# A two-block sequence kernel: heads outermost in a batch's layout, and loads, splits, adapters, end of block 0 and first pairs reordered

## Chip, cores and metric

The kernel runs on one core of a Trainium2 chip. The metric is the device time of one execution in microseconds, as the median of several runs. Everything is computed in fp32 quality: TensorE (PE) multiplies in the fp32r format, and each operand is split into a high and a low part, so that one product takes three matmuls (high x high, high x low, low x high; `split3`).

## The reference

The input x has shape (128 samples, 32, 512). "Heads" below are the 32 positions of the second axis. Cut to what is computed:

```python
# block 0: per head h a long convolution over the 512 columns (S4 kernel K[h]), masked by length
y  = causal_conv(x * mask, K) * mask + x * mask * D[h]          # K from exp(dt*A) sums, sines and exponentials
t  = y @ W_base.T + b_base                                     # 512 -> 512
g  = softmax(y @ W_gate.T) - sigmoid(y @ W_thr + b_thr) / 8     # 8 experts
w  = relu(g); w = w / sum(w)
x1 = x + t + 2 * einsum(y @ A_w.T (rank 16 per expert), w, B_w)
# block 1: per sample an adapter id picks A and B (rank 16)
z  = x1 @ base_weight.T + base_bias + (x1 @ A[id].T) @ B[id].T
a, b = z @ (gate_w * (gate_su @ gate_sv)).T, z @ (up_w * (up_su @ up_sv)).T     # 512 -> 1792
out = x1 + (silu(a) * b) @ (down_w * (down_su @ down_sv)).T                      # 1792 -> 512
```

## The kernel before

Features lie on the 128 partitions (512 = KD 4 blocks of 128). Each engine runs a queue of instructions written out by hand, with semaphores between them; nothing is reordered at run time. The engines are TensorE (PE), VectorE (DVE), ScalarE (ACT), GpSimd (POOL) and SyncE (SP). SP issues nearly all DMAs.

**Start.** SP loads small parameters, scales, the block 0 weights and x of the first batch. ACT, as its first work, issues the 14 loads of gate and up weights (L646 to L650). Then it makes the high parts of scales, ag and moeb (L651 to L655), and after those the sines of the phases in two halves (L657 to L663) and the exponential of the decays (L665). DVE reduces the phases, waits for the sines at L958, and makes the factors of the kernels. PE multiplies them out (L1340 to L1346), and the split kernels go through DRAM and come back as Toeplitz tiles, one for each head (`load_toep`).

**Block 0** has 32 steps s, one for each head; four heads make a batch b (8 batches). In step s PE runs, in this order: conv(s) (12 matmuls), mixture(s-6), lora_and_gates(s-1), each fourth step transpose_h, the scale matmuls of a gate/up or down tile in certain slots, and base(s-4). u_high(s+1) and y_high(s) on ACT and u_low(s+1), mask_y(s), make_x1(s-6), y_low(s) on DVE feed it. base(n) needs make_x1(n-2), since two PSUM banks alternate. xa (the input of a batch) and yt_r (its convolved output) have the head as the innermost index, so `head_of` takes one element in four:

```python
return v[:, :, :, j].rearrange("p k b -> p (k b)")            # v: [128, KD, 128 samples, 4 heads]
```

lora_and_gates(h) uses such a view of yt_r as weights, four pairs of matmuls of 276 and 138 columns. POOL makes combinations of gate and up weights (the products of block 1 are done in a seven-product scheme) and then gathers the adapters' A for the first group, 32 gathers on one semaphore a_in. at_high(0, u) on ACT and at_low(0, u) on DVE split them in slots s = 24, 26, 28, 30; the first waits for all 32.

**End of block 0.** PE: mixture(26), lora_and_gates(31), base(28), mixture(27), base(29), transpose_h(7), base(30), base(31), mixture(28) to (31), then lora_h(0, 0). base(30) and base(31) use the two banks of the scale tiles. DVE: xt_low of the first half, make_x1(26), expert weights of batch 7, make_x1(27), xt_low of the second half, the last x1 parts, hwt_low, four splits of proj, and then make_x1 of the last four with a split after each.

**Block 1** has four groups g of 32 samples. A unit is 8 samples. lora_h multiplies a unit's columns of x1 with A, project and lora_out fill z. `unit_cols` picks the unit's columns: before, 8 runs of 32 elements (8 samples x 4 heads). Then come 7 pairs of seven products each, in four double banks a to d, and the down projection. In pair p of a group DVE runs w_low(q+6), w_low(q+7), the sum u2, w_low(q+8), the sums u3 and c22, w_low(q+9) and so on. Product 5 (bank c) waits for u3_made, product 6 for c22_made.

## Time and profile before

| what | value |
|---|---|
| median of 3 runs | 1317.04 us (1315.14 to 1317.22) |
| profiled execution, its own time | 1317.83 us |
| its span, first to last instruction | 1316.0 us |
| mean granted PE clock | 0.987 of full speed |
| busy: PE, DVE, ACT, POOL | 1242.5, 849.5, 528.4, 219.7 us |
| DMA moved | 180.87 MB, mean 137 GB/s |

All durations come from the profiled execution. 1.83 us of its time lie outside the span. PE is named twice in the profile: PE is the matmul, PEld the load of its weights, which may overlap the matmul before it. Ends of matmuls are modelled, so distances between starts are safer than durations. A wait in brackets is the idle time of the engine just before the instruction, and what ended it.

### The profile page before, as it was taken

The page shows a single profiled execution, that of the slowest core. Times are in us where ns is not written, and L with a number is a line of the kernel's source. Part 1 is how long each engine was busy: PE and PEld are TensorE (multiplying, and loading weights), DVE is VectorE, ACT ScalarE, POOL GpSimd, SP SyncE. Part 2 cuts the span into 40 slices and gives each one's busy share as a digit, 9 for nine tenths or more (in the row PEclk, how much of TensorE's full clock was granted, in tenths as well). Part 3 has the DMA queues.
Part 4 walks back from the last instruction along what each step waited for, and adds up shares of the span by engine and source line. Part 5 has one row for each costly group of instructions (what it writes and reads, how often), then busy time and mean ns, then how long its engine had stood idle before and what let it go on. Part 6 is the DMA issues. An engine that isn't in the chain of part 4 may idle for free.

```text
span 1316.0 us, 15711 instructions
## 1 busy us (share of the span) xinstructions
PE 1242.5 (94%) x5832; PEld 1050.7 (80%) x5832; DVE 849.5 (65%) x1308; ACT 528.4 (40%) x875; POOL 219.7 (17%) x221
## 2 busy tenths in 40 slices
PE   0589999799999999999999999999999999999998
PEld 0579998697878888888888888878888887888886
DVE  8577776576377667645676765476766646666653
ACT  0444333233353335525433454344344535343442
POOL 5033336400110000532000025210000520000000
PEclk9889999899999999999999999999999999999999
DMA  9365777564332234631322455222326530323332
GB/s 301 109 218 183 243 243 235 187 193 169 107 122 92 82 111 155 222 120 38 106 97 81 133 172 176 78 91 96 104 80 200 190 107 25 113 92 108 112 124 85
DMA packets 99342, 180.87 MB, mean 137 GB/s; under 512 B 9282, under 2 KB 59586, under 8 KB 93507
## 3 DMA queue, kind: packets, MB, share of 16 engines
q1 hardware_dynamic: 86498, 164.13, 37.8%
q0 software_dynamic: 5376, 8.40, 2.0%
q10 hardware_dynamic: 7392, 7.34, 1.8%
q8 instruction: 47, 0.77, 0.2%
q14 instruction: 29, 0.23, 0.1%
HBM read 146.39 MB, written 33.46 MB: 137 GB/s over the span
## 4 chain that ended last, share of the span: by engine, by line
PE 86%; DVE 5%; POOL 2%; ACTq 2%; ACT 2%; issue 2%; DMA 1%; SPq 0%; POOLq 0%; DVEq 0%
PE bank_c L1327 20%; PE bank_a L1327 19%; PE bank_d L1327 19%; PE bank_b L1327 13%; PE ps_base L1327 6%; PE ps_conv L1327 3%; POOL a_first L602 2%; ACTq L649 2%; PE ps_ag L1369 2%; PE ps_ag L1371 1%; DVE w_r L887 0%; DVE z_r L887 0%; PE ps_scale L1407 0%; PE ps_scale L1327 0%; DVE u L1270 0%
## 5 line engine op out<-in xcount | busy, mean ns | idle before, releaser
L887 DVE TENSOR_TENSOR w_r<-raw,w_r 128x512 fp32r<-128x512 f32 x308 | 208.0, 686 | 36.5 <-ACT w_r L643 36.5
L643 ACT ACTIVATE w_r<-raw 128x512 fp32r<-128x512 f32 x308 | 183.6, 620 | 67.3 <-PE bank_b L1327 50.1
L602 POOL DMA_INDIRECT low_raw<-in_lora_a,ia_u x96 | 99.7, 1039 | 607.2 <-DVE at_r L887 510.9
L1327 PE MATMUL bank_c<-z_r,w_r 128*128 128x512 f32 x672 | 161.9, 390 | 6.4 <-DVE u L1270 6.4
L1327 PE MATMUL bank_a<-z_r,w_r 128*128 128x512 f32 x672 | 161.6, 389 | 1.2 <-ACT s L836 1.2
L1327 PE MATMUL bank_d<-z_r,w_r 128*128 128x512 f32 x672 | 161.4, 389 | 0.0
L1327 PEld LDWEIGHTS bank_c<-z_r,w_r 128*128 128x128 f32 x672 | 125.8, 188 | 34.0 <-issue 8.0
L1327 PEld LDWEIGHTS bank_a<-z_r,w_r 128*128 128x128 f32 x672 | 125.8, 188 | 27.5 <-issue 1.6
L1327 PEld LDWEIGHTS bank_d<-z_r,w_r 128*128 128x128 f32 x672 | 126.2, 188 | 26.2
L887 DVE TENSOR_TENSOR act_r<-act,act_r 128x512 fp32r<-128x512 f32 x112 | 77.1, 691 | 89.7 <-ACT act_r L643 89.6
L643 ACT ACTIVATE act_r<-act 128x512 fp32r<-128x512 f32 x112 | 70.0, 628 | 109.6 <-PE bank_b L1327 66.4
L1327 PE MATMUL ps_base<-yt_r,base_r 128*128 128x512 f32 x360 | 90.9, 402 | 8.5 <-DVE x1t L1043 8.5
L643 ACT ACTIVATE yt_r<-ym 128x512 fp32r<-128x512 f32 x32 | 36.4, 1137 | 127.7 <-DVE ym L1029 127.7
L1327 PEld LDWEIGHTS ps_base<-yt_r,base_r 128*128 128x128 f32 x360 | 67.8, 194 | 23.1 <-DVE x1t L1043 9.4
L1327 PE MATMUL bank_a<-act_r,w_r 128*128 128x512 f32 x336 | 85.2, 389 | 0.0
L1327 PE MATMUL bank_b<-act_r,w_r 128*128 128x512 f32 x336 | 85.2, 389 | 0.0
L1327 PE MATMUL bank_c<-act_r,w_r 128*128 128x512 f32 x336 | 85.2, 389 | 0.0
L1327 PE MATMUL bank_d<-act_r,w_r 128*128 128x512 f32 x336 | 85.2, 389 | 0.0
L1327 PE MATMUL bank_b<-z_r,w_r 128*128 128x512 f32 x336 | 80.7, 389 | 0.0
L887 DVE TENSOR_TENSOR z_r<-z,z_r 128x512 fp32r<-128x512 f32 x48 | 31.8, 690 | 66.2 <-ACT z_r L643 65.4
L1264 DVE TENSOR_TENSOR u<-s,bank_b 128x1024 f32<-128x1024 f32 x28 | 34.2, 1220 | 61.7 <-PE bank_b L1327 61.7
L1327 PEld LDWEIGHTS bank_a<-act_r,w_r 128*128 128x128 f32 x336 | 63.1, 188 | 13.1
(228 smaller groups left out, 1902.3 us busy)
## 6 DMA issues: line engine op xcount, KB each, us to landing
raw<-gate_up_scratch SPq DMA_DIRECT2D x28, 1024.0 KB, 5.1
raw<-gate_up_scratch SPq DMA_DIRECT2D x28, 768.0 KB, 4.4
toep<-kernel_scratch SPq DMA_DIRECT2D x32, 512.0 KB, 4.2
raw<-down_scratch SPq DMA_DIRECT2D x16, 1024.0 KB, 5.2
raw<-down_scratch SPq DMA_DIRECT2D x16, 768.0 KB, 4.6
xa<-in_x_t SPq DMA_DIRECT2D x8, 1024.0 KB, 8.3
x_scratch<-x1t SPq DMA_DIRECT2D x8, 1024.0 KB, 6.1
res<-x_scratch SPq DMA_DIRECT2D x8, 1024.0 KB, 6.6
```

What stands on the lines that cost most here:

```text
L602: pool.indirect_dma_start(dst, None, t["lora_a"], bass.IndirectOffsetOnAxis(ap=ia_u[:, sample:sample + 1], axis=0)).then_inc(a_in, 16)
L643: return act.activation(out, in_, ACT.Copy)
L649: act.dma_start(gu[m][:, :, cols], t[name].rearrange("(k p) i -> p k i", p=P)[:, :, cols]).then_inc(s_big, 16)
L887: return dve.tensor_tensor(out, whole, high_.bitcast(F32), ALU.subtract)
L1264: dve.tensor_tensor(u2[:], s1[:], BB[:], ALU.add).then_inc(u2_made, 1)
L1327: last = pe.matmul(out, wk[a], xk[b], start=start and n == 0, stop=stop and n == total - 1, skip_group_check=more)
L1369: pe.matmul(ps_ag[:, 0:2 * AGW], yt_r[b % 2][:, 0, k, :, j], ag_r[:, k].rearrange("p s n -> p (s n)"), start=k == 0, stop=False)
L1371: last = pe.matmul(ps_ag[:, 0:AGW], yt_r[b % 2][:, 1, k, :, j], ag_r[:, k, 0], start=False, stop=k == KD - 1)
```

## The change

Layout: xa, yt_r, and with them x in DRAM, the batch's columns in PSUM, hwt and x1, have the head outside the sample. A head is then 128 elements in a row, and a unit's columns are 32 runs of 8 elements instead of 8 runs of 32. x1t and the result keep their place per batch, with the head outside the 16 samples of a half group. make_x1 writes through a four-dimensional view (runs of 16).

Bias of block 0's base: no longer added in make_x1 but when x1 is split (ACT's Identity with bias, DVE's three-operand form) and at the last evacuation.

Order: SP issues the 14 gate and up loads, behind its other first loads. ACT makes sines and exponential first and the three high parts after them. DVE runs u_low(1) and the low parts of ag and moeb right behind u_low(0), ahead of the scales. The first group's gathers count on a semaphore for each unit, and the slots of at_high and at_low are 25, 26, 28, 30. At the end of block 0 PE runs base(30), base(31), base(28), mixture(27), transpose_h(7), base(29). DVE runs make_x1(29) ahead of the split of x1(28), and so on. In the first pair of each group w_low(q+6) to (q+8) come after c22.

The diff, cut to its core (left out: the input's and output's host layout, the slots' lines, the removed lines that return word for word elsewhere):

```diff
+AT_SLOTS = (25, 26, 28, 30)
...
-        xa = place("xa", [P, XSLOTS, KD, P, HB], F32, 57344)
+        xa = place("xa", [P, XSLOTS, KD, HB, P], F32, 57344)
...
-        yt_r = [place(f"yt_r{n}", [P, 2, KD, P, HB], F32R, o) for n, o in ((0, 106496), (1, 150848))]
+        yt_r = [place(f"yt_r{n}", [P, 2, KD, HB, P], F32R, o) for n, o in ((0, 106496), (1, 150848))]
...
+        a_first_in = [sem(f"first_adapter_a_in{n}") for n in range(UNITS)]
...
-            return v[:, :, :, j].rearrange("p k b -> p (k b)")
+            return v[:, :, j, :]
...
+        def by_block(v):
...
+            return v.rearrange("p (k b) -> p k b", b=P)
...
-            return v.rearrange("p (n b h) -> p n (b h)", b=HS, h=HB)[:, :, 8 * HB * (u % 2):8 * HB * (u % 2 + 1)]
...
+            for pr in range(PAIRS):
+                cols = slice(2 * P * pr, 2 * P * (pr + 1))
+                for m, name in enumerate(("gate_wt", "up_wt")):
+                    sp.dma_start(gu[m][:, :, cols], t[name].rearrange("(k p) i -> p k i", p=P)[:, :, cols]
+                                 ).then_inc(s_big, 16)
...
-            sp.wait_ge(xl_split, 6)
+            sp.wait_ge(xl_split, 2 * KD)
...
-                                            ).then_inc(a_in, 16)
+                                            ).then_inc(a_in if g else a_first_in[u], 16)
...
-                    act.dma_start(gu[m][:, :, cols], t[name].rearrange("(k p) i -> p k i", p=P)[:, :, cols]
-                                  ).then_inc(s_big, 16)
-            act.wait_ge(s_scl, 16)
-            high(scales_h[:], scales_raw[:]).then_inc(s_thi, 1)
-            act.wait_ge(s_w0, 48)
-            high(ag_r[:, :, 0], ag_raw[:])
-            high(moeb_r[:, 0], moeb_raw[:]).then_inc(s_whi, 1)
...
+            act.wait_ge(s_scl, 16)
+            high(scales_h[:], scales_raw[:]).then_inc(s_thi, 1)
+            act.wait_ge(s_w0, 48)
+            high(ag_r[:, :, 0], ag_raw[:])
+            high(moeb_r[:, 0], moeb_raw[:]).then_inc(s_whi, 1)
...
-                high(ut_r[:, h % 2, 0], head_of(xa[:, b % XSLOTS], j)).then_inc(ut_hi, 1)
+                high(by_block(ut_r[:, h % 2, 0]), head_of(xa[:, b % XSLOTS], j)).then_inc(ut_hi, 1)
...
-                high(head_of(yt_r[b % 2][:, 0], j), ym[:]).then_inc(yt_hi, 1)
+                high(head_of(yt_r[b % 2][:, 0], j), by_block(ym[:])).then_inc(yt_hi, 1)
...
-                    act.wait_ge(a_in, 128 * (UNITS * g + u + 1))
+                    act.wait_ge(a_in, 128 * (UNITS * (g - 1) + u + 1))
...
-                    act.wait_ge(a_in, 128 * UNITS)
+                    act.wait_ge(a_first_in[u], 128)
...
-                high(xt_r[g % 2][:, 0, half, k, 0:n * HB * HS].rearrange("p (b n) -> p b n", b=n),
-                     xt[g % 2][:, 0:n, k, :]).then_inc(xt_hi, 1)
+                act.activation(xt_r[g % 2][:, 0, half, k, 0:n * HB * HS].rearrange("p (b n) -> p b n", b=n),
+                               xt[g % 2][:, 0:n, k, :], ACT.Identity, bias=bias0[:, k:k + 1]).then_inc(xt_hi, 1)
...
+            def late_high(b, k):
+                act.activation(xt_r[0][:, 0, :, k, b * HB * HS:(b + 1) * HB * HS], x1t[:, b % 2, 0:2, k],
+                               ACT.Identity, bias=bias0[:, k:k + 1]).then_inc(xl_hi, 1)
-            for half in range(2):
-                high(xt_r[0][:, 0, half, :, 384:448], x1t[:, 0, half]).then_inc(xl_hi, 1)
+            for k in range(KD):
+                late_high(NB - 2, k)
...
-                high(xt_r[0][:, 0, :, k, 448:512], x1t[:, 1, 0:2, k]).then_inc(xl_hi, 1)
+                late_high(NB - 1, k)
...
-                low(ut_r[:, h % 2, 1], head_of(xa[:, b % XSLOTS], j), ut_r[:, h % 2, 0]
+                low(by_block(ut_r[:, h % 2, 1]), head_of(xa[:, b % XSLOTS], j), by_block(ut_r[:, h % 2, 0])
...
+            u_low(1)
+            dve.wait_ge(s_whi, 1)
+            low(ag_r[:, :, 1], ag_raw[:], ag_r[:, :, 0])
+            low(moeb_r[:, 1], moeb_raw[:], moeb_r[:, 0]).then_inc(s_wsp, 1)
...
-                low(head_of(yt_r[b % 2][:, 1], j), ym[:], head_of(yt_r[b % 2][:, 0], j)).then_inc(yt_done, 1)
+                low(head_of(yt_r[b % 2][:, 1], j), by_block(ym[:]), head_of(yt_r[b % 2][:, 0], j)).then_inc(yt_done, 1)
...
-                dve.scalar_tensor_tensor(
-                    x1t[:, b % 2, :, o], base_bank(n)[:].rearrange("p (g n) -> p g n", g=8), bias0[:, o:o + 1],
-                    xa[:, b % XSLOTS, o].rearrange("p (g b) h -> p g (b h)", g=8), ALU.add, ALU.add
-                    ).then_inc(x1_done, 1)
+                dve.tensor_tensor(x1t[:, b % 2, :, o].rearrange("p g (h b) -> p h g b", b=HS),
+                                  base_bank(n)[:].rearrange("p (h g b) -> p h g b", h=HB, b=HS),
+                                  xa[:, b % XSLOTS, o].rearrange("p h (g b) -> p h g b", b=HS), ALU.add
+                                  ).then_inc(x1_done, 1)
...
-                low(part[1], xt[g % 2][:, 0:n, k, :], part[0]).then_inc(xt_split, 1)
+                dve.scalar_tensor_tensor(part[1], xt[g % 2][:, 0:n, k, :], bias0[:, k:k + 1], part[0].bitcast(F32),
+                                         ALU.add, ALU.subtract).then_inc(xt_split, 1)
...
+            def late_low(b, k):
+                dve.wait_ge(xl_hi, KD * (b - NB + 2) + k + 1)
+                part = [xt_r[0][:, i, :, k, b * HB * HS:(b + 1) * HB * HS] for i in range(2)]
+                dve.scalar_tensor_tensor(part[1], x1t[:, b % 2, 0:2, k], bias0[:, k:k + 1], part[0].bitcast(F32),
+                                         ALU.add, ALU.subtract).then_inc(xl_split, 1)
...
-                if s + 1 < SEQ:
+                if 0 < s < SEQ - 1:
...
-            for half in range(2):
-                dve.wait_ge(xl_hi, half + 1)
-                low(xt_r[0][:, 1, half, :, 384:448], x1t[:, 0, half], xt_r[0][:, 0, half, :, 384:448]
-                    ).then_inc(xl_split, 1)
+            for k in range(KD):
+                late_low(NB - 2, k)
...
-            for k in range(KD):
-                make_x1(HB * (NB - 1) + k)
-                dve.wait_ge(xl_hi, 3 + k)
-                low(xt_r[0][:, 1, :, k, 448:512], x1t[:, 1, 0:2, k], xt_r[0][:, 0, :, k, 448:512]
-                    ).then_inc(xl_split, 1)
+            make_x1(SEQ - 4)
+            for k in range(1, KD):
+                make_x1(SEQ - 4 + k)
+                late_low(NB - 1, k - 1)
+            late_low(NB - 1, KD - 1)
...
-                dve.tensor_tensor(res[:, :, o], OUT_BANK[half][o].rearrange("p (b n) -> p b n", b=NB), res[:, :, o],
-                                  ALU.add).then_inc(out_made, 1)
+                dve.scalar_tensor_tensor(res[:, :, o], OUT_BANK[half][o].rearrange("p (b n) -> p b n", b=NB),
+                                         bias0[:, o:o + 1], res[:, :, o], ALU.add, ALU.add).then_inc(out_made, 1)
...
-                w_low(q + 6)
-                w_low(q + 7)
+                if p:
+                    w_low(q + 6)
+                    w_low(q + 7)
...
-                w_low(q + 8)
+                if p:
+                    w_low(q + 8)
...
-                w_low(q + 9)
+                for i in range(9 if p else 6, 10):
+                    w_low(q + i)
...
-                    pe.matmul(ps_ag[:, 0:2 * AGW], yt_r[b % 2][:, 0, k, :, j], ag_r[:, k].rearrange("p s n -> p (s n)"),
+                    pe.matmul(ps_ag[:, 0:2 * AGW], yt_r[b % 2][:, 0, k, j], ag_r[:, k].rearrange("p s n -> p (s n)"),
...
-                    last = pe.matmul(ps_ag[:, 0:AGW], yt_r[b % 2][:, 1, k, :, j], ag_r[:, k, 0], start=False,
+                    last = pe.matmul(ps_ag[:, 0:AGW], yt_r[b % 2][:, 1, k, j], ag_r[:, k, 0], start=False,
...
-                       [[yt_r[b % 2][:, part, k].rearrange("p b h -> p (b h)") for part in range(2)]
+                       [[yt_r[b % 2][:, part, k].rearrange("p h b -> p (h b)") for part in range(2)]
...
-                    last = pe.transpose(ps_th[:].rearrange("p (b h) -> p b h", h=HB)[:, :, j], hw[:, j, :], ident[:])
+                    last = pe.transpose(ps_th[:, j * P:(j + 1) * P], hw[:, j, :], ident[:])
...
+            base(SEQ - 2)
+            base(SEQ - 1)
...
+            transpose_h(NB - 1)
...
-            transpose_h(NB - 1)
-            base(SEQ - 2)
-            base(SEQ - 1)
...
-                        pe.wait_ge(xl_split, 3 + k)
+                        pe.wait_ge(xl_split, KD + k + 1)
...
-                                  [[hm_r[:, u % 2, part].rearrange("p (n b) -> p n b", n=NB) for part in range(2)]],
+                                  [[hm_r[:, u % 2, part].rearrange("p (h b) -> p h b", b=8) for part in range(2)]],
...
-        "x_t": con(a["x"].transpose(1, 2, 0)[:, back].reshape(NB, HB, KD, P, BATCH).transpose(0, 3, 2, 4, 1)
+        "x_t": con(a["x"].transpose(1, 2, 0)[:, back].reshape(NB, HB, KD, P, BATCH).transpose(0, 3, 2, 1, 4)
...

```

## Rows read from the trace of the kernel before

**Rows 1.** The page: busy time by engine, and shares of the chain.

```profile
PE 1242.5 (94%) x5832; PEld 1050.7 (80%) x5832; DVE 849.5 (65%) x1308; ACT 528.4 (40%) x875; POOL 219.7 (17%) x221
...
PE 86%; DVE 5%; POOL 2%; ACTq 2%; ACT 2%; issue 2%; DMA 1%; SPq 0%; POOLq 0%; DVEq 0%
```

**Rows 2.** Windows: busy time and count per engine, PE clock, DMA share, GB/s.

```profile
150.00:200.00 50.00, 50.00 (x257) 45.26 (x257) 38.04 (x72) 18.92 (x27) 15.98 (x19) 1.00 0.77 250
...
36.00:39.00 3.00, 0.00 (x0) 0.00 (x0) 0.00 (x0) 2.98 (x4) 0.00 (x0) 1.00 1.10 346
...
39.00:42.00 3.00, 0.00 (x0) 0.00 (x0) 0.00 (x0) 2.99 (x6) 0.00 (x0) 1.00 0.16 54
```

**Rows 3.** Timeline of the start: start us, us, engine, line, out<-in, [idle before].

```profile
29.32 0.54 DVE L951 TENSOR_SCALAR ph_t<-ph_t,offs 128x512 f32<-128x512 f32 x1
...
31.78 1.75 ACTq L649 DMA_DIRECT2D up_w<-in_up_wt  x1
...
32.88 0.19 DVE L957 SCALAR_TENSOR_TENSOR em<-e_p,em 128x32 f32<-128x32 f32 x1
...
40.21 0.45 ACT L661 ACTIVATE trig<-ph_t 128x288 f32<-128x288 f32 x1
...
43.12 0.22 DVE L961 SCALAR_TENSOR_TENSOR cw<-em,trig 128x32 f32<-128x32 f32 x1 [10.04 <-ACT trig L661]
...
49.50 1.03 PE L1341 MATMUL ps_conv<-dpad,ident 1*16 1x512 f32 x2 [1.42 <-DVE pfac L979]
```

**Rows 4.** Timeline of steps 0 to 4 of block 0.

```profile
65.52 10.59 SPq L407 DMA_DIRECT2D toep<-kernel_scratch  x3
...
73.70 2.02 PE L1327 MATMUL ps_conv<-ut_r,toep 128*128 128x512 f32 x12
...
91.18 1.03 PE L1327 MATMUL ps_base<-yt_r,base_r 128*128 128x512 f32 x3
```

**Rows 5.** Timeline of the weight loads (PEld) in single steps.

```profile
248.47 0.42 PEld L1398 LDWEIGHTS ps_th<-ident,hw 128*128 128x128 f32 x4
...
248.85 0.30 PEld L1413 LDWEIGHTS ps_scale<-scales_r 128*128 128x128 f32 x2
...
279.05 0.31 PEld L1369 LDWEIGHTS ps_ag<-ag_r,yt_r 128*128 128x128 f32 x1
...
280.90 2.63 PEld L1327 LDWEIGHTS ps_base<-yt_r,base_r 128*128 128x128 f32 x12
...
339.31 2.95 PEld L1327 LDWEIGHTS bank_c<-xt_r,at_r 128*128 128x128 f32 x24
```

**Rows 6.** Groups by form: xcount | busy us, mean ns | idle before.

```profile
L887 DVE TENSOR_TENSOR yt_r<-ym,yt_r 128x512 fp32r<-128x512 f32 x32 | 35.8, 1120 | 18.6 <-ACT yt_r L643 18.6
...
L887 DVE TENSOR_TENSOR at_r<-a_first,at_r 128x512 fp32r<-128x512 f32 x4 | 2.7, 683 | 7.2 <-ACT at_r L643 7.2
```

**Rows 7.** Timeline around the gathers and step 25.

```profile
208.21 1.12 POOL L602 DMA_INDIRECT a_first<-in_lora_a,ia_u  x1 [5.50 <-DMA gate_up_scratch<-up_w]
...
249.61 0.94 POOL L602 DMA_INDIRECT a_first<-in_lora_a,ia_u  x1 [0.30 <-issue]
...
252.49 0.63 ACT L643 ACTIVATE at_r<-a_first 128x512 fp32r<-128x512 f32 x1 [9.28 <-DMA a_first<-in_lora_a,ia_u]
...
256.54 4.76 PEld L1327 LDWEIGHTS ps_base<-yt_r,base_r 128*128 128x128 f32 x12 [7.38 <-DVE x1t L1043]
```

**Rows 8.** Waits of PE and its weight loads: us in total, times, longest.

```profile
PEld ps_base L1327 <- DVE x1t L1043: 9.4, 2, 7.4
...
PEld bank_c L1327 <- issue: 8.0, 4, 2.1
...
PE bank_c L1327 <- DVE u L1270: 6.4, 4, 1.7
```

**Rows 9.** Timeline of the weight loads around the end of block 0.

```profile
309.28 0.79 PEld L1327 LDWEIGHTS ps_base<-yt_r,base_r 128*128 128x128 f32 x4
...
329.80 2.85 PEld L1327 LDWEIGHTS bank_a<-xt_r,at_r 128*128 128x128 f32 x15 [0.91 <-DVE xt_r L887]
```

More of the change, by code:

```diff
@@ L326, in head_of @@
         def head_of(v, j):
[L328 removed]
+            return v[:, :, j, :]
+        def by_block(v):
+            return v.rearrange("p (k b) -> p k b", b=P)
         def unit_cols(v, u):
[L332 removed]
+            return v.rearrange("p (h b) -> p h b", b=HS)[:, :, 8 * (u % 2):8 * (u % 2 + 1)]
         MUL_ORDER = ((0, 0), (1, 1), (1, 0), (0, 1))
@@ L379, in load_x @@
             def load_x(b):
-                sp.dma_start(xa[:, b % XSLOTS].rearrange("p j b h -> p (j b h)"), x_t[b]
+                sp.dma_start(xa[:, b % XSLOTS].rearrange("p j h b -> p (j h b)"), x_t[b]
                              ).then_inc(x_in[b % XSLOTS], 16)
@@ L645, in _ @@
             act.wait_ge(s_par, 48)
-            for pr in range(PAIRS):
-                cols = slice(2 * P * pr, 2 * P * (pr + 1))
-                for m, name in enumerate(("gate_wt", "up_wt")):
-                    act.dma_start(gu[m][:, :, cols], t[name].rearrange("(k p) i -> p k i", p=P)[:, :, cols]
-                                  ).then_inc(s_big, 16)
-            act.wait_ge(s_scl, 16)
-            high(scales_h[:], scales_raw[:]).then_inc(s_thi, 1)
-            act.wait_ge(s_w0, 48)
-            high(ag_r[:, :, 0], ag_raw[:])
-            high(moeb_r[:, 0], moeb_raw[:]).then_inc(s_whi, 1)
             for q in range(SEQ // HQ):
@@ L732, in _ @@
                     high(base_r[:, 0], base_raw[:]).then_inc(s_whi, 1)
-                if s in (24, 26, 28, 30):
-                    at_high(0, (s - 24) // 2)
+                if s in AT_SLOTS:
+                    at_high(0, AT_SLOTS.index(s))
                 if s == SEQ - 1:
@@ L1145, in _ @@
                     scale_down(c)
-                if s in (24, 26, 28, 30):
-                    at_low(0, (s - 24) // 2)
+                if s in AT_SLOTS:
+                    at_low(0, AT_SLOTS.index(s))
             for k in range(KD):
@@ L1611 @@
     p = np.arange(P)
-    token = np.arange(UT) // HB % 8
+    token = np.arange(UT) % 8
     data = {
@@ L1652 @@
     r = run_bass_kernel_spmd(nc, [arrays], core_ids=[0])
-    o = r.results[0]["out_x"].reshape(NG, 2, P, NB, KD, HS, HB)[:, :, ::-1]
-    return np.ascontiguousarray(o.transpose(0, 1, 5, 3, 6, 4, 2)).reshape(BATCH, SEQ, DIM)
+    o = r.results[0]["out_x"].reshape(NG, 2, P, NB, KD, HB, HS)[:, :, ::-1]
+    return np.ascontiguousarray(o.transpose(0, 1, 6, 3, 5, 4, 2)).reshape(BATCH, SEQ, DIM)
```

4 lines of the change are left out of this document (removed).

## Prediction

> **What bounds the kernel now.** I read the page first. TensorE (PE) is busy for 1242.5 of 1316.0 us and holds 86% of the chain that ended last [rows 1]. So most of any gain must be PE time taken away, or PE idle time closed. The windows show two kinds of stretch. In 150 to 200 us PE has no gap while VectorE (DVE), ScalarE (ACT) and GpSimd (POOL) are far from full, and the DMA engines are at 0.77 [rows 2]. Before 43 us PE does nothing at all: it waits for the sines. The timelines then show four places where PE waits or works slowly. They are the start [rows 3, 4], the weight loads of lora_and_gates [rows 5], one stall in step 25 of block 0 [rows 7], and the first pair of each group in block 1 [rows 8]. The end of block 0 is a fifth, smaller one [rows 8, 9].
>
> **The start.** ACT issues 14 weight loads, and the last issue ends at 33.53. Only then come the three splits and, at 40.21, the first sine, although the second half of the phases was ready at 29.32 + 0.54 = 29.86 [rows 3]. DVE is ready for the sines at 32.88 + 0.19 = 33.07 and starts L961 at 43.12. The change puts the loads on SP's queue and the splits behind the exponential. Sines of both halves took 43.12 - 40.21 = 2.9 us, so even run together after 29.86 they end at 32.8, just inside 33.07. L961 starts at 33.1 and everything that hangs on it follows: PE's kernel matmuls move from 49.50 to 39.5. That is **10.0 us**. The three splits then lie in the time in which ACT waits for the kernels.
> What could eat this is SP's queue. SP has to issue 14 more loads ahead of its wait for the zeros, and the zeros, the kernel stores and the Toeplitz loads stand behind them in the same rings. In 36 to 39 us the loads still ran at 346 GB/s, at a time when only ACT's queue was being issued, and by 39 to 42 they were down to 54 GB/s [rows 2]. One queue thus carries the full rate, and the bytes are the same. The loads end at 40 to 42 us, since the gate and up loads start some microseconds later. The first kernel store needs PE's first 16 kernels and both splits of them, some 4 us after 39.5, so this is hidden by 2 us or so. Without that cover each late microsecond counts once.
>
> **The first steps.** Toeplitz tile 2 is issued behind DVE's scales_r and two 1 MB x loads, at 65.52, and conv(2) starts at 73.70, just 8.2 us later [rows 4]. DVE now also runs u_low(1) and two weight splits ahead of scales_r: 0.6 + 1.4 us and one wait, about 2.2. So conv(2) moves only 10.0 - 2.2 = 7.8, perhaps 8.2. On the other hand u_low(1) no longer holds conv(1). Steps 2 to 4 were bound by DVE and by a half clock: conv(2) to base(0) took 91.18 - 73.70 = 17.5 us. With DVE's u and y splits cheaper and three heads of lora_and_gates shorter (next part, 3 x 0.94) I expect about 13. By base(0) the shift is therefore 8 + 4.5 = 12.5, which is **2.5 us** beyond the first term. Bounds: 9 us in all if DVE still sets the pace, 15 if PE does from conv(2) on.
>
> **Heads outermost.** lora_and_gates loads its weights from yt_r with one element every 16 bytes. Its eight loads start from 279.05 on and base's first follows at 280.90: 1.85 us, 231 ns for each load, the same for 276 and for 138 columns, so the load is the limit [rows 5]. With contiguous weights the four transposes of 128 columns pass in 248.85 - 248.47 = 0.38, 95 ns each. 24 loads under matmuls of 256 columns take 2.95, 123 ns each [rows 5]. Contiguous, a pair costs about 130 + 98 ns and a head 0.91 us: 0.94 saved. Heads 4 to 31 run where PE has no gap: 28 x 0.94 = 26.3. Bounds for one head: 1.05 if the columns alone limit, 0.35 if no load overlaps the next and each takes about 190 ns, so 10 to 29 us in all. The same stride made DVE's split of y 1120 ns, while its split of a_first in runs of 16 elements takes 683 [rows 6]. make_x1 now has runs of 16 and one operand fewer, so I cost it at 0.69, no more than before. With the splits of u and y DVE gets about 0.87 us a step shorter, nearly what PE loses, and it had far more room [rows 2], so PE stays the bound. One guard is close. In the ten steps without scale matmuls base needs make_x1(s-6), which ends some 1.45 us after the convolution (two DVE operations of 0.69), and PE would be there after the mixture's three matmuls, 0.6, and 0.91, 1.5 in all. I take off 1.0 for it: **25.3 us**. A step takes about 7.6 us now: from base(24) at 280.90 to base(28) at 309.28, the last without its convolution of 2.0, (28.4 + 2.0) / 4 [rows 4, 5, 9]. It would take 6.6, and the DMA share would go from 0.77 to about 0.89. Toeplitz loads have a lead of nearly two steps, so that stays hidden; with the lead gone each late load would cost its lateness.
> The price may be paid in block 1: lora_h streams runs of 8 instead of 32 elements and lora_out writes such runs, 48 + 48 matmuls a group, 384 in all. I cost them at nothing. The transposes above wrote one element in four of PSUM and took no longer than 95 ns. Whole groups of 8 are nearer to the contiguous rows than to the stride of yt_r. The upper bound is the rate of that stride, 231 / 128 = 1.8 ns an element.
>
> **The stall in step 25.** at_high(0, 0) waits for all 32 gathers. The last starts at 249.61, ACT's split at 252.49 (9.28 idle), and u_high(26) and y_high(25) stand behind it; on DVE at_low and u_low(26) stand ahead of mask_y(25) and make_x1(19), for which base(21) waits. PE's weight loads stop at 248.85 + 0.30 = 249.15 and go on at 256.54 [rows 5, 7]. That is 7.4 us. Then base's twelve loads take 4.76 where those at 280.90 take 2.63: 2.1 us. With a semaphore for each unit and slots 25, 26, 28, 30, unit u is there (u + 1)/4 of 41.4 us after the first gather, plus 2.9. The first gather (208.21, in step 20) moves to about 208.2 - 12.5 - 16 x 0.94 = 181; PE's 249.15 in step 25 moves to 249.2 - 12.5 - 21 x 0.94 = 217. Unit 0 arrives at 194, 20 us ahead of its slot; unit 3 at 225, and its slot in step 30 is at about 217 + 5 x 6.6 = 250. Nothing waits: **9.5 us**. Unit 0 comes nearest to being late.
>
> **The end of block 0.** base(29) waits 9.4 - 7.4 = 2.0 us for make_x1 [rows 8]. The new order fills that with base(30) and base(31), but make_x1(27) now comes five microseconds later and DVE's queue stands behind it: four xt_low, four late_low, hwt_low and four proj splits, 6 us. Counted from the end of lora_and_gates(31), 309.3, the last quarter of lora_h started at 329.80, 20.5 later [rows 9]. In the new order I get 9.8 (make_x1(27)) + 6 + 3.6 (four make_x1 and the late splits, now overlapped with ACT) = 19.4. **1.0 us**, bounds -1 and +2.
>
> **First pairs.** In each group product 5 waits for u3, because w_low of tiles 6 and 7 stand ahead of DVE's sum u2 in its queue. PE idles four times, 6.4 us in all by the matmuls and 8.0 by the weight loads [rows 8]. Three w_low of 0.62 move behind the sums, so u3 is ready before product 4 ends. The w_low come later than before, but tile 6 is split 1.9 us into product 5's 2.7. At c12 there may be 0.2 us to give back. **7.2 us**, bounds 5 and 8. The bias moves into ACT's Identity and DVE's three-operand form, off PE's path; 0.06 at the last evacuation.
>
> **Sum:** 10.0 + 2.5 + 25.3 + 9.5 + 1.0 + 7.2 = 55.5. The profiled execution took 1317.83 (span 1316.0), so 1262.3. It lies 0.8 above the median of the runs, so 1261.5 in the median: I say 1261.
>
> **Rivals.**
> (1) The weight loads get faster but PE doesn't: make_x1, x loads or the DMA rings take over at a step near 7 us. Half of 25.3 is lost: 1274. For it: the guard above is 0.05 us wide. Against it: the shares of DVE and DMA in that stretch [rows 2]. 0.15.
> (2) SP's longer queue holds back zeros and kernel stores, so that half of the first term is lost: 1266. 0.08.
> (3) The short runs cost lora_out some time: a doubling of its 192 matmuls from about 0.12 gives 23 us, 1284. The transposes speak against it. 0.05. The Trainium skill, PSUM — Partial Sum Buffer, section Specifications (TRN2), says that any non-contiguous access to PSUM slows matmuls significantly; by that rule this rival would hold, and the 95 ns of the transposes doesn't agree with it.
> (4) The other side: runs of 8 stream as badly as the stride of yt_r, 1.8 ns an element. 256 columns then take 461 ns instead of 120, 384 x 0.34 = 131 us, less 55.5 gained: 1392, slower. It turns the sign from 55.5 / 384 = 145 ns a matmul on. Runs of 16 elements cost DVE nothing where the stride cost it 0.44 us [rows 6], so 0.02. The Trainium skill, SBUF — State Buffer, section Specifications, gives SBUF lines of 16 bytes that want two hits or more each; by that rule a run of 8 is free and this rival is void, and the slow stride of 16 bytes agrees with it.
> (5) PE's clock stays high in steps 0 to 4 too, where it now falls as it does at 256.54, and DVE never sets the pace: 5 to 10 us more, 1253. 0.10.
> The forecast itself, with all steps in: 0.60.
>
> **Chances and range.** No change to tell from the runs would be within 0.2%, 2.6 us. All cases but (3) at large cost and (4) are faster by 30 us or more: faster 0.97, same 0.01, slower 0.02. The range takes in (1), (2) and (5): 1248 to 1278.
>
> **What the profile would show.** First matmul of the kernels near 39.5; L961 near 33.1; no SP wait for a gate load after 40. Weight loads of lora_and_gates about 0.9 us a head; a block 0 step of 6.2 to 6.7 us instead of 7.6. No gap of PE in step 25. lora_h and lora_out still near 120 ns a matmul. No wait of bank_c for u in first pairs. It is wrong if DVE or DMA releases PE's base or conv in most steps, or if the 256-column matmuls of block 1 grow.

## The result and the profile after

The changed kernel takes 1270.8 us (median of 4 runs, 1269.8 to 1271.4) against 1317.1 before: ratio 0.9645, interval 0.9625 to 0.9666. It is 46.3 us faster; 55.5 were predicted, 1261. The profiled execution took 1270.88 us, span 1269.1. The page after answers to [rows 1]: PE lost 27 us of busy time, and 20 us of its idle time are gone.

```profile
PE 1215.3 (96%) x5832; PEld 1021.3 (80%) x5832; DVE 827.4 (65%) x1310; ACT 500.0 (39%) x876; POOL 215.5 (17%) x221
...
PE 87%; DVE 8%; DMA 3%; issue 1%; ACT 1%; SPq 0%; DVEq 0%; ACTq 0%
```

**Start.** The timeline after answers to [rows 3] and [rows 4].

```profile
33.15 0.22 DVE L973 SCALAR_TENSOR_TENSOR cw<-em,trig 128x32 f32<-128x32 f32 x1
...
39.67 1.88 PE L1361 MATMUL ps_conv<-dpad,ident 1*16 1x512 f32 x2 [2.96 <-DVE pfac L991]
...
53.87 4.04 PE L1347 MATMUL ps_conv<-ut_r,toep 128*128 128x512 f32 x24
...
56.65 0.83 SPq L387 DMA_DIRECT2D xa<-in_x_t  x2
57.52 1.43 SPq L420 DMA_DIRECT2D toep<-kernel_scratch  x2
...
65.71 2.58 PE L1347 MATMUL ps_conv<-ut_r,toep 128*128 128x512 f32 x6 [2.69 <-issue]
```

DVE and PE start where they should: 33.15 and 39.67, 9.8 sooner. But PE's first two matmuls take 1.88 where they took 1.03, and conv(0), at 62.2 before, comes only 8.3 sooner. The windows after (columns as in [rows 2]) show why: from 39.6 on PE's granted clock is 0.5, the lower of its two levels (1.2 GHz, not 2.4). Before, it came down about 1 us into the same matmuls.

```profile
36.00:39.00 3.00, 0.71 (x7) 0.47 (x5) 2.86 (x7) 2.12 (x3) 0.71 (x2) 1.00 1.11 349
39.00:42.00 3.00, 2.33 (x12) 0.65 (x13) 1.69 (x7) 0.00 (x0) 0.00 (x0) 0.56 0.53 167
...
60.00:66.00 6.00, 3.28 (x13) 3.02 (x14) 3.70 (x7) 2.89 (x5) 0.23 (x1) 0.50 0.99 395
150.00:200.00 50.00, 50.00 (x282) 44.08 (x282) 31.90 (x71) 12.71 (x28) 22.30 (x26) 1.00 0.76 240
```

The loads end in the second window, at full rate until then. SP issued the zeros at 36.7, so its queue held nothing back. conv(2) moved by 8.0 and still waited 2.7 us for its tile, behind two 1 MB x loads. base(0) starts at 79.67 instead of 91.18.

**A head of lora_and_gates.** First and last of its eight loads, and what follows, answer to [rows 5]; base(1) and base(5) give the pace.

```profile
87.58 2.61 PEld L1347 LDWEIGHTS ps_base<-yt_r,base_r 128*128 128x128 f32 x12
...
114.80 2.61 PEld L1347 LDWEIGHTS ps_base<-yt_r,base_r 128*128 128x128 f32 x12
...
120.05 0.19 PEld L1389 LDWEIGHTS ps_ag<-ag_r,yt_r 128*128 128x128 f32 x1
120.28 0.19 PEld L1391 LDWEIGHTS ps_ag<-ag_r,yt_r 128*128 128x128 f32 x1
...
121.12 0.54 PEld L1427 LDWEIGHTS ps_scale<-scales_r 128*128 128x128 f32 x4
```

A head takes 1.07 us: 0.23 for the first load and 0.12 for each of the other seven. It took 1.85, so 0.78 is saved, not 0.94. A step is (114.80 - 87.58) / 4 = 6.8 us; the same four steps took (128.99 - 98.68) / 4 = 7.58. The Trainium skill, TensorE: Matmul & The Clock Gate, section LDWEIGHTS (loading the stationary operand), prices a load by its columns, 1.2 of them per ns. By that, an estimate for 128 columns is 107 ns; the 120 measured here are 12% above it.

**A new wait in step 22.** SP's queue, then ACT and PE in the same stretch.

```profile
194.23 1.85 SPq L449 DMA_DIRECT2D dstage<-in_down_wt  x4
196.12 0.43 SPq L457 DMA_DIRECT2D x_scratch<-x1t  x1
196.60 0.69 SPq L387 DMA_DIRECT2D xa<-in_x_t  x1
...
208.89 0.63 ACT L656 ACTIVATE ut_r<-xa 128x512 fp32r<-128x512 f32 x1 [6.42 <-DMA xa<-in_x_t]
...
211.50 3.02 PE L1347 MATMUL ps_base<-yt_r,base_r 128*128 128x512 f32 x12 [2.04 <-DVE x1t L1059]
```

The x load is issued behind 2 MB of other transfers and lands after 12 us. ACT waited 19.0 us for x in 5 waits (4.6 in 3 before), and 2.5 of it reached PE here. The wait of [rows 7] is gone. The waits of PE and its loads after answer to [rows 8].

```profile
PEld ps_base L1347 <- DVE x1t L1059: 3.5, 3, 2.5
...
PEld ps_conv L1347 <- issue: 2.9, 1, 2.9
...
PEld bank_d L1347 <- issue: 2.1, 4, 0.7
```

bank_c's four waits are gone; bank_d now waits four times, in the second product of the next pair, which needs the sum c12. The loads around the end of block 0 answer to [rows 9].

```profile
270.35 5.34 PEld L1347 LDWEIGHTS ps_scale<-yt_r,base_r 128*128 128x128 f32 x24
...
292.08 5.32 PEld L1347 LDWEIGHTS bank_b<-xt_r,proj_r 128*128 128x128 f32 x24
```

From the end of lora_and_gates(31) to project it is 292.08 - 270.35 = 21.7 us, where it was 23.25 (309.28 to 332.53).

**lora_h and lora_out** kept their durations with runs of 8. Groups by form, after and then before:

```profile
L1347 PE MATMUL bank_c<-xt_r,at_r 128*128 128x256 f32 x96 | 12.0, 281 | 0.0
L1347 PE MATMUL bank_b<-hm_r,bg_r 128*128 128x256 f32 x48 | 7.0, 282 | 0.0
```

```profile
L1327 PE MATMUL bank_c<-xt_r,at_r 128*128 128x256 f32 x96 | 12.2, 283 | 0.0
L1327 PE MATMUL bank_b<-hm_r,bg_r 128*128 128x256 f32 x48 | 7.0, 282 | 0.0
```

### The profile page after: what moved, and what is told of

Same layout as the page of the kernel before. It is cut to its first block, busy times and chain, and to the rows that moved or that the text cites. A ratio compares the mean times of both kernels' runs of the same rounds, so it can differ in the third digit from the quotient of the medians.

```text
span 1269.1 us, 15715 instructions
## 1 busy us (share of the span) xinstructions
PE 1215.3 (96%) x5832; PEld 1021.3 (80%) x5832; DVE 827.4 (65%) x1310; ACT 500.0 (39%) x876; POOL 215.5 (17%) x221
## 4 chain that ended last, share of the span: by engine, by line
PE 87%; DVE 8%; DMA 3%; issue 1%; ACT 1%; SPq 0%; DVEq 0%; ACTq 0%
PE bank_a L1347 20%; PE bank_c L1347 20%; PE bank_d L1347 20%; PE bank_b L1347 14%; PE ps_base L1347 6%; PE ps_conv L1347 3%; DMA xa<-in_x_t 2%; PE ps_ag L1389 1%; DMA raw<-gate_up_scratch 1%; DVE ph_t L949 1%; DVE z_r L899 1%; PE ps_scale L1427 1%; DVE x1t L1059 0%; PE ps_ag L1391 0%; PE ps_scale L1347 0%
## 5 line engine op out<-in xcount | busy, mean ns | idle before, releaser
L1347 PEld LDWEIGHTS bank_c<-act_r,w_r 128*128 128x128 f32 x336 | 63.1, 188 | 13.1
L1347 PEld LDWEIGHTS bank_b<-z_r,w_r 128*128 128x128 f32 x336 | 63.1, 188 | 13.1
```

Source lines behind the costliest of these rows:

```text
L1347: last = pe.matmul(out, wk[a], xk[b], start=start and n == 0, stop=stop and n == total - 1, skip_group_check=more)
```

## Experiments

Twelve kernels, each in five runs beside the kernel before (its medians were 1317.1 to 1318.3). All start from the changed kernel, "1270.8". Its own interval is 0.9625 to 0.9666, 2.7 us to either side, and theirs are 1.7 to 2.5, so a difference of 1 or 2 us is read from the trace and not from the median alone.

A trace is of one execution, and PE's clock differs from one to the next. Eight kernels share their start up to conv(0), the changed one and experiments 3 to 6 and 8 to 10, and conv(0) starts between 52.33 and 54.28 us in them. The clock can also fall behind PE's wait in step 22 (211.50 above). Base took 3.0 us there after waits of 1.45 to 2.04 us (changed kernel, experiments 4 to 8), and 4.36 and 4.49 after 2.03 and 2.14 (experiments 3 and 10). The start of experiment 6:

```profile
39.55 1.03 PE L1361 MATMUL ps_conv<-dpad,ident 1*16 1x512 f32 x2 [3.55 <-DVE pfac L991]
...
52.33 4.04 PE L1347 MATMUL ps_conv<-ut_r,toep 128*128 128x512 f32 x24
```

Where a trace is compared below, "from base(0)" leaves the start out: it counts from the start of base(0) to the end of the span, 1189.4 us in the changed kernel.

**1. Layout alone.** All four reorderings are taken back, and the layout and the moved bias stay.

> The changed kernel with all four reorderings taken back (start, adapters' gathers, end of block 0, first pairs); only heads outermost and the moved bias stay. Theory A (read from the two traces): a head of lora_and_gates costs 1.08 us instead of 1.85, so 0.77 less, not 0.94; over 31 heads that is 24, and about 3 us of it go to x loads that come late and 1.5 us to a longer wait for the gathers, since PE now gets sooner to step 25: 1317 - 24 + 4.5 = 1297.5. Theory B (the sum as predicted, 25.3 and 2.8 for the first heads): 1289. A gap of under 10 us to the kernel before would mean that most of the layout's gain comes only together with the reorderings.

1296.3 us (0.9834, 0.9820 to 0.9848), 20.9 less than before. Theory A. Waits of the loads, and ACT's waits for x and for the gathers:

```profile
PEld ps_base L1342 <- DVE x1t L1054: 13.9, 4, 9.0
```

```profile
215.97 0.63 ACT L650 ACTIVATE ut_r<-xa 128x512 fp32r<-128x512 f32 x1 [6.04 <-DMA xa<-in_x_t]
...
237.82 0.63 ACT L650 ACTIVATE at_r<-a_first 128x512 fp32r<-128x512 f32 x1 [11.13 <-DMA a_first<-in_lora_a,ia_u]
```

31 heads at 0.78 are 24.2. The stall in step 25 grew from 7.4 to 9.0 by itself, since the gathers keep their pace and the steps are shorter, and x is late here too, with the old start. The late x load thus belongs to the layout and not to the reordering.

**2. Start as before.**

```diff
-                    sp.dma_start(gu[m][:, :, cols], t[name].rearrange("(k p) i -> p k i", p=P)[:, :, cols]
+                    act.dma_start(gu[m][:, :, cols], t[name].rearrange("(k p) i -> p k i", p=P)[:, :, cols]
...
-            u_low(1)
...
-                if 0 < s < SEQ - 1:
+                if s + 1 < SEQ:
```

> The changed kernel with the start as before (ACT issues the 14 gate and up loads and makes the three high parts first; u_low(1) and the low parts of ag and moeb at their old places). Theory A (traces): base(0) moved by 11.5 us, of which three shorter heads are 2.4, so the start is worth 9.1: 1279.9. Theory B (as predicted, 12.5 less 2.8): 1280.5. Rival: the SP queue takes half back, 5: 1276.

(ACT's three high parts and DVE's low parts of ag and moeb go back to their old places with them.) 1278.6 us (0.9701, 0.9688 to 0.9714), 7.8 more: less than either theory, more than the rival. In its profiled execution, 6.2 us above that of the changed kernel, PE's clock stayed at full speed through the kernels' matmuls, from 49.63 on:

```profile
50.00:52.00 2.00, 2.00 (x35) 1.09 (x34) 0.68 (x5) 0.27 (x1) 0.00 (x0) 1.00 0.04 9
```

conv(0) starts at 60.62 there and at 53.87 in the changed kernel. So of the 10.0 us by which the kernels' matmuls start sooner, 3.2 are paid back by a slower PE behind them, in these two executions. In experiment 1's, which has the same old start, the clock did fall: conv(0) starts at 62.56 and base(0) at 87.19, where this one has 85.76 and the changed kernel 79.67. So the start is worth 6.1 or 7.5 us at base(0), as the clock goes, beside 7.8 in the medians. The mean clock of this kernel's five executions runs from 0.992 to 0.997; the changed kernel's is 0.992 or 0.993 each time.

**3. Gathers as before** (one semaphore, slots 24, 26, 28, 30).

```diff
-AT_SLOTS = (25, 26, 28, 30)
+AT_SLOTS = (24, 26, 28, 30)
-                                            ).then_inc(a_in if g else a_first_in[u], 16)
+                                            ).then_inc(a_in, 16)
-                    act.wait_ge(a_first_in[u], 128)
+                    act.wait_ge(a_in, 128 * UNITS)
```

> The changed kernel with one semaphore for all 32 gathers and slots 24, 26, 28, 30 as before. Theory A (traces): the last gather lands near 228.6 + 2.9 = 231.5 and ACT would reach the split near 224.9, so ACT stands 6.6 us instead of 9.3 and PE loses 2.7 us less than the 9.5 it lost before: 6.8 us, 1277.6. Theory B (as predicted, 9.5 whole): 1280.3. Rival: faster steps let PE reach step 25 sooner after the first gather, by 4 steps of 0.8, and it loses 12.5: 1283.

1280.7 us (0.9724, 0.9705 to 0.9743), 9.9 more. The prediction's 9.5 holds, and the 6.8 of theory A doesn't: it took ACT's time at slot 25 where the old order waits a slot sooner.

```profile
230.88 0.63 ACT L656 ACTIVATE at_r<-a_first 128x512 fp32r<-128x512 f32 x1 [9.52 <-DMA a_first<-in_lora_a,ia_u]
```

```profile
234.09 3.90 PEld L1347 LDWEIGHTS ps_base<-yt_r,base_r 128*128 128x128 f32 x12 [7.39 <-DVE x1t L1059]
```

ACT's 9.52 and PE's 7.39 look like [rows 7] over again, but part of that is chance. Step 22 took 1.6 us longer in this execution, since the clock fell behind the wait for x, so PE came later to gathers that keep their own pace. In experiment 1, where it didn't, the stall is 9.0. Base behind the stall takes 3.90, not 4.76.

**4. First pairs as before.**

```diff
-                if p:
-                    w_low(q + 6)
-                    w_low(q + 7)
+                w_low(q + 6)
+                w_low(q + 7)
...
-                if p:
-                    w_low(q + 8)
+                w_low(q + 8)
...
-                for i in range(9 if p else 6, 10):
+                for i in range(9, 10):
```

> The changed kernel with the first pair of each group as before (w_low(q+6) to (q+8) ahead of the sums). Theory A (traces): a group gains 2.06 us at bank_c and gives back 0.6 at bank_d of the next pair and at c12, so 4 x 1.45 = 5.8: 1276.6. Theory B (as predicted, 7.2): 1278.0.

1276.7 us (0.9687, 0.9673 to 0.9700), 5.9 more: theory A by its number (1276.6), though theory B's 1278.0 is only 0.3 beyond the end of the interval. The waits of the loads part them: 8.1 us at bank_c come back and 2.1 at bank_d go, 6.0.

**5. End of block 0 as before**, PE's order and DVE's.

```diff
-            base(SEQ - 2)
-            base(SEQ - 1)
             base(SEQ - 4)
             mixture(SEQ - 5)
-            transpose_h(NB - 1)
             base(SEQ - 3)
+            transpose_h(NB - 1)
+            base(SEQ - 2)
+            base(SEQ - 1)
```

> The changed kernel with the end of block 0 as before on PE and DVE (base(28), mixture(27), base(29), transpose_h(7), base(30), base(31), and each of the last make_x1 right ahead of its split). Theory A (traces: 21.7 us from the end of lora_and_gates(31) to the first project, 23.2 before): 1.5 us slower than the changed kernel, 1272.3. Theory B (as predicted): 1.0, 1271.8. Rival: other work now covers the gap of base(29) and it is within 0.3 us.

1273.4 us (0.9667, 0.9653 to 0.9680), 2.6 more. (The diff shows PE's order; DVE's make_x1 and late_low go back too.) From the end of lora_and_gates(31) to project it takes 24.3 us, 2.6 more than in the changed kernel and 1.1 more than before. Most of the 1.1 is a new wait ahead of base(28), for make_x1(26):

```profile
267.19 1.32 DVE L1122 TENSOR_TENSOR dstage<-dstage,ps_scale 128x512 f32<-128x512 f32 x2 [1.44 <-DMA dstage<-in_down_wt]
...
271.28 2.60 PEld L1345 LDWEIGHTS ps_base<-yt_r,base_r 128*128 128x128 f32 x12 [1.48 <-DVE x1t L1059]
```

PE is 0.8 us sooner there, by its shorter head, and DVE had to wait for down weights. The wait ahead of base(29) is 0.8 shorter than before (1.24 for 2.03), and with the bias each of the last four make_x1 with its split takes 0.09 more (1.42 for 1.33). That is 1.5 - 0.8 + 0.4 = 1.1. The new order covers the first wait with base(30) and base(31).

With 7.8, 9.9, 5.9 and 2.6 for the four reorderings and 20.9 for the layout, the sum is 47.1, beside 46.3 measured. The parts add up, within intervals of about 2 us each.

**6. What sets the pace of a head.** The low pass gets 276 columns instead of 138; its sum then holds the low x low part too.

```diff
-                    last = pe.matmul(ps_ag[:, 0:AGW], yt_r[b % 2][:, 1, k, j], ag_r[:, k, 0], start=False,
+                    last = pe.matmul(ps_ag[:, 0:2 * AGW], yt_r[b % 2][:, 1, k, j], ag_r[:, k].rearrange("p s n -> p (s n)"),
```

> The changed kernel with the low pass of lora_and_gates over both parts of the weights too, 276 columns instead of 138, 124 matmuls in all (the sum then holds the low x low part as well). Theory A: the loads of the contiguous weights set the pace of a head, about 120 ns each whatever the columns, and the pair's 0.24 us are two of them: the wider matmul hides, within 1 us of 1270.8, and the eight loads of a head still take 1.08 us. Theory B (as predicted, 130 + 98, so columns count): the low matmul grows from 98 or 110 to 120 or 130 ns, or by the 58 ns of its 138 columns in the extreme: 3 to 7 us, 1274 to 1278.

1271.4 us (0.9648, 0.9635 to 0.9661): no difference in the medians. A head in step 9:

```profile
125.17 0.19 PEld L1389 LDWEIGHTS ps_ag<-ag_r,yt_r 128*128 128x128 f32 x1
125.39 0.19 PEld L1391 LDWEIGHTS ps_ag<-ag_r,yt_r 128*128 128x128 f32 x1
...
126.28 0.55 PEld L1427 LDWEIGHTS ps_scale<-scales_r 128*128 128x128 f32 x4
```

1.11 us instead of 1.07, with a third more columns (552 for 414 a pair). The loads set the pace, contiguous as well as strided. The 0.04 us of 31 heads are 1.2 in all, and from base(0) this execution is 1.1 longer than the changed kernel's: so theory B's mechanism is there too, with 1.2 us where it had 3 to 7.

**7. A longer first keep_busy**, `keep_busy(40)` for `keep_busy(26)`.

> The changed kernel with 40 instead of 26 transposes in the first keep_busy, 14 x 0.2 = 2.8 us, which fills PE's idle time of 2.96 us ahead of the kernels' matmuls. Theory A: the granted clock fell to 0.50 at 39.6 because PE had stood idle, and the kernels' matmuls cost 1.6 us by it: 1270.8 - 1.6 = 1269.2, and the first group of them comes back to 1.0 us. Theory B: the small matmuls of the kernels bring the clock down whatever runs ahead of them: within 0.5 us of 1270.8.

1269.0 us (0.9630, 0.9615 to 0.9645), 1.8 less. PE's pause shrank only to 2.2 us, since the later transposes took less than 0.2 each. In this execution the clock fell about 1.4 us later than in the changed kernel's:

```profile
39.60:41.00 1.40, 1.30 (x14) 0.45 (x15) 1.11 (x7) 0.00 (x0) 0.00 (x0) 1.00 0.58 193
41.00:43.00 2.00, 2.00 (x29) 1.07 (x24) 0.24 (x1) 0.59 (x1) 0.00 (x0) 0.56 0.04 10
```

conv(0) starts at 52.46, 1.4 sooner. That fits theory A, but doesn't show it: in experiment 6, with 26 transposes and a pause of 3.55 us, the clock fell as late and conv(0) started at 52.33. Nor do the medians part A (1269.2) from B (within 0.5 of 1270.8), with intervals of about 2 us. Whether a longer keep_busy helps by itself stays open.

**8. Toeplitz tiles 2 and 3 ahead of x(1) and x(2).**

```diff
-            for b in range(1, XSLOTS):
-                load_x(b)
...
                     load_toep(s + 2)
+                if s + 1 < XSLOTS:
+                    load_x(s + 1)
```

> The changed kernel with the 1 MB loads of x(1) and x(2) behind Toeplitz tiles 2 and 3 in SP's queue, not ahead of them. Theory A: conv(2) waited 2.9 us because tile 2 stood behind DVE's scales_r and two x loads; without that it starts at about 62.8 instead of 65.7: 1270.8 - 2.9 = 1267.9. Rival: the split of base_w on DVE and the clock at half hold base(0) anyway, and of this gap only about 1 us reaches the end: 1269.8.

1269.0 us (0.9630, 0.9615 to 0.9646), 1.8 less: between theory A (2.9) and the rival (1.0). PE's timeline:

```profile
61.76 2.14 PE L1347 MATMUL ps_conv<-ut_r,toep 128*128 128x512 f32 x12 [0.63 <-DVE ut_r L899]
...
72.83 3.78 PE L1347 MATMUL ps_conv<-ut_r,toep 128*128 128x512 f32 x12
78.03 2.96 PE L1347 MATMUL ps_base<-yt_r,base_r 128*128 128x512 f32 x12
```

conv(2) comes 3.9 us sooner, base(0) only 1.6; conv(0) is no sooner here (54.01). In between DVE splits base_w and scales gate and up weights, and PE waits 1.9 us for it at 71.6. The clock falls, and conv(4) takes 3.78 for 2.1. DVE paces steps 2 to 4.

**9. The x load first**, ahead of the x1 store and of the down weights.

```diff
+                if s >= 9 and s % HB == 1:
+                    sp.wait_ge(x1_done, HB * ((s - 9) // HB + 1))
+                    if XSLOTS <= (s - 1) // HB + 1 < NB:
+                        load_x((s - 1) // HB + 1)
+                    store_x1((s - 9) // HB)
                 if s == DN_SLOTS[0] - 1:
...
-                if s >= 9 and s % HB == 1:
-                    store_x1((s - 9) // HB)
-                    if XSLOTS <= (s - 1) // HB + 1 < NB:
-                        load_x((s - 1) // HB + 1)
```

> The changed kernel with the x load of a batch ahead of the x1 store, and in step 21 both ahead of the four loads of down weights. Theory A: x loads come late because of what is issued just ahead of them; the load at 196.6 is issued about 2 us sooner and shares the engines with 2 MB less, so PE's waits of 2.5 and 0.5 us go: 1270.8 - 3.0 = 1267.8. Rival: a load of 1 MB is as slow whatever stands ahead, since the engines are at 0.8 all the time, or the down weights now come late in its place: within 1 us of 1270.8.

1269.4 us (0.9639, 0.9624 to 0.9654), 1.5 less. DMA issues (KB, median us to landing) of this kernel and, below, of the changed one:

```profile
xa<-in_x_t SPq DMA_DIRECT2D x8, 1024.0 KB, 7.0
x_scratch<-x1t SPq DMA_DIRECT2D x8, 1024.0 KB, 9.4
```

```profile
xa<-in_x_t SPq DMA_DIRECT2D x8, 1024.0 KB, 9.6
x_scratch<-x1t SPq DMA_DIRECT2D x8, 1024.0 KB, 6.5
```

The lateness moved from the load to the store: ACT waits 1.3 us for x instead of 19.0, and PE's stall in step 22 is gone. The order of issue was the cause. The median shows half of the 3 us, and from base(0) the trace shows 2.1; PE waits 0.9 us at another place instead (236.35). Experiment 12 shows what is late there.

**10. One split between the sums.** In first pairs w_low(q+6) goes between u2 and u3.

> The changed kernel with w_low(q+6) between the sums u2 and u3 in the first pair of each group, and only tiles 7 to 9 behind c22. Theory A: u2 (1.22) and one split (0.62) fit into product 3's 2.6 us, so product 5 still isn't held, and the 0.6 us that bank_d and c12 give back in each group goes: 1270.8 - 2.4 = 1268.4. Rival: u3 comes late again by part of the split: within 1 us of 1270.8 or above.

1270.2 us (0.9641, 0.9626 to 0.9655): the rival. bank_d no longer waits, and bank_c waits again, up to 0.45 us; four waits of 2.1 us in all were exchanged for four of 1.4. (The trace is of the slowest of the five executions, 1273.3.)

**11. Six edits together.** Those of 7 to 9, a second keep_busy of 42 instead of 52, ACT's high part of base_w ahead of y_high(0), and w_low(q+6) ahead of u2.

> Six edits of the changed kernel's order together: 40 transposes in the first keep_busy and 42 in the second, Toeplitz tiles 2 and 3 ahead of x(1) and x(2), the x load ahead of the x1 store and of the down weights, ACT's high part of base_w ahead of y_high(0), and w_low(q+6) back ahead of u2 in first pairs, into DVE's 1.2 us of waiting there. Theory A: the gains add, 1.8 (first keep_busy), 1.8 (Toeplitz first), 1.4 (x first), 1.0 (second keep_busy), 1.0 (base_w) and 2.0 (pairs), 9.0: 1261.8. Rival: DVE paces the first steps, so that the four edits ahead of base(0) give together no more than one or two of them, 2.5 with 1.4 and 1.0 behind: 1265.9.

1265.9 us (0.9605, 0.9592 to 0.9618), 4.9 less. The start gave the most: in the profiled execution PE's pause was 1.0 us, the clock stayed high, and base(0) started at 72.24, 7.4 sooner.

```profile
41.00:45.00 4.00, 4.00 (x68) 3.04 (x65) 1.45 (x3) 1.98 (x4) 0.00 (x0) 1.00 0.12 24
```

The rival had this time to the tenth, 1265.9, but by luck: it expected 2.5 us from the edits ahead of base(0), and they gave 7.4. From base(0) the execution is 2.3 longer than the changed kernel's. The last edit cost time there: DVE has no free place ahead of u2, and bank_c waits four times again, where bank_d had waited 2.1.

```profile
PEld bank_c L1349 <- issue: 4.0, 4, 1.1
```

**12. The best version.** As 11, but first pairs and end of block 0 mended by what the traces showed. The diff is against experiment 11, and cut.

```diff
-                w_low(q + 6)
                 if p:
+                    w_low(q + 6)
...
-                for i in range(9 if p else 7, 10):
+                for i in range(9 if p else 6, 10 if p else 9):
...
-                w_low(q + 10)
+                w_low(q + 10 if p else q + 9)
...
-                w_low(q + 11)
+                w_low(q + 11 if p else q + 10)
...
+                if not p:
+                    w_low(q + 11)
                 w_low(q + 12)
...
             weigh_experts(NB - 1)
-            make_x1(SEQ - 5)
+            for k in range(KD):
+                dve.wait_ge(proj_hi, k + 1)
+                low(proj_r[:, 1, k], proj_raw[:, k], proj_r[:, 0, k]).then_inc(proj_split, 1)
             for k in range(KD):
                 xt_low(0, 1, k)
+            make_x1(SEQ - 5)
...
-            for k in range(KD):
-                dve.wait_ge(proj_hi, k + 1)
-                low(proj_r[:, 1, k], proj_raw[:, k], proj_r[:, 0, k]).then_inc(proj_split, 1)
```

> The six edits with two exchanged and one added. First pairs: w_low(q+6) goes back behind c22, and one w_low more leaves the stretch ahead of c12, so that tiles 9, 10 and 11 are each split one place later. End of block 0: DVE makes the four splits of proj and the second half's four xt_low ahead of make_x1(27), in the 4.3 us in which it waits for PE, not behind it. Theory A: with six edits bank_c waited 4.0 us (4 times 1.1) for u3 behind that w_low; this goes, and bank_d's 2.1 doesn't come back, 4.0; at the end the four last make_x1 come 2.5 to 3 us sooner: 1265.9 - 4.0 - 2.7 = 1259.2. Rival: PE's second wait at the end of block 0 is for the expert weights (hwt) and not for DVE's queue, and a late w_low makes a product of the next pair wait: 1263 to 1266.

1260.4 us (0.9566, 0.9553 to 0.9579), 10.4 less than the changed kernel and 56.6 less than the kernel before: theory A, 1.2 us short. The waits for bank_c and bank_d are gone, and PE goes from lora_and_gates(31) to project in 19.5 us (263.46 to 282.98) instead of 21.7. The longest waits that are left, on the loads:

```profile
PEld ps_ag L1393 <- DVE yt_r L901: 4.1, 2, 3.3
PEld ps_base L1351 <- DVE x1t L1061: 2.7, 3, 2.0
```

The first is DVE in step 1. The second comes from the down weights, which are now the load behind the others: DVE stood for them ahead of make_x1. It cost more than the wait: PE's clock fell behind it in this execution, and base took 4.62 us for 3.0.

```profile
226.15 0.69 DVE L1124 TENSOR_TENSOR dstage<-dstage,ps_scale 128x512 f32<-128x512 f32 x1 [3.87 <-DMA dstage<-in_down_wt]
```

```profile
230.22 4.62 PE L1351 MATMUL ps_base<-yt_r,base_r 128*128 128x512 f32 x12 [1.83 <-DVE x1t L1061]
```

## Why the prediction was right, and where it wasn't

The sign, the parts and most of the places were right; the time was 9.8 us too low, inside the range. Step by step:

- **Start, 10.0 predicted.** 9.8 us at PE's first kernel matmul. SP's queue was hidden as said, and rival (2) didn't come true. What the step left out is PE's own clock. Before, it was at full level for the first microsecond of the kernels' matmuls; in the changed kernel's trace it was at half for all of them, and 8.3 were left at conv(0). The pause ahead of them had grown from 1.4 to 3.0 us, but that this is the cause isn't shown: after a pause of 3.55 in experiment 6, 9.9 were left.
- **First steps, 2.5 predicted.** conv(2) moved by 8.0, as said; base(0) by 11.5, not 12.5. Undoing the start cost 7.8 in the medians, where 12.5 less three heads, 9.7, was predicted. Experiment 8 shows two things that held it, two x loads ahead of a Toeplitz tile and DVE; the clock is the third, by the traces of 2 and 11.
- **Heads outermost, 25.3 predicted: this is the step that failed.** "A pair costs about 130 + 98 ns and a head 0.91 us" took the 98 from transposes and let the first load pass free. A head costs 1.07: seven times 120 ns and 0.23 us for the first. So a step takes 6.8 us, outside the 6.2 to 6.7 that the prediction named. 28 heads give 21.8 instead of 26.3, so 4.5 are missing. Experiment 6 shows that loads and not columns set this pace. The 1.0 taken off for the guard of make_x1 was not needed: in the changed kernel's trace, up to the end of block 0, base waited for it only where x was late.
- **What was said to be hidden.** The step looked at the Toeplitz loads' lead and at a DMA share of 0.89. The share came to 0.85 in 110 to 150 us and 0.76 in 150 to 200, Toeplitz loads were in time, and the x load was late: 2.5 us at one place, 0.5 at another. This is the milder end of rival (1); experiment 9 shows the order in SP's queue behind it, experiment 1 that the layout brings it.
- **Stall in step 25, 9.5 predicted.** 9.9 by experiment 3.
- **End of block 0, 1.0 predicted.** 1.5 against before by the traces, 2.6 against the old order by experiment 5. The prediction left out a wait that the shorter head brings, 1.5 us ahead of base(28), and about 0.4 for the bias; the new order hides the first.
- **First pairs, 7.2 predicted.** 5.9 by experiment 4. bank_c gives 8.0 of the loads' time, and three w_low behind the sums cost 2.1 at bank_d. That is the place the prediction named, c12, but it allowed 0.2 us there, and it is 0.5 in each of the four groups.
- **Rivals (3) and (4)** fell: lora_h and lora_out stayed at 281 to 283 ns. The Trainium skill, PSUM — Partial Sum Buffer, section Specifications (TRN2), says that any non-contiguous access slows matmuls significantly. By that, lora_out would be slower than lora_h, which writes its 256 columns in a row. It takes 282 against 281 ns, with runs of 32 as with runs of 8, so the traces don't agree. The Trainium skill, SBUF — State Buffer, section Specifications (TRN2), wants two hits or more in each line of 16 bytes for full bandwidth. The traces agree: loads at a stride of 16 bytes came every 231 ns, contiguous ones every 120, and runs of 8 cost nothing.

What fell short is 1.7 at the clock, 4.5 at the heads, 3.0 for x and 1.3 in the pairs, 10.5. What came out above is 0.7 in the first steps, 1.0 for the guard, 0.4 at the stall and 0.5 at the end, 2.6. That is 7.9 of the 9.2 by which the sum was too high (55.5 beside 46.3); about 1.3 us have no place of their own here.

## What to carry to other kernels

A stride that no longer hurts the weight load leaves the load itself: price a chain of matmuls of few columns by the interval of contiguous loads in the same format, and add the first load of the chain. When PE gets faster, read for every transfer how long before its use it is issued and what stands ahead of it in the same queue; stores can wait, and loads of the next batch can't. Before a split is moved out of the way of a sum, count the engine's queue up to the next sum that PE waits for: if the engine has no idle time in between, the wait only moves.
